# Two stacked recurrences on one core: at a chunk's last step, ScalarE writes GpSimd's copy of the state before it writes half 1 of TensorE's

## The chip, the cores and the metric

The kernel runs on one core of one Trainium2 chip. The engines are TensorE (PE in the rows, its weight loads PEld), VectorE (DVE), ScalarE (ACT), GpSimd (POOL) and SyncE (SP), which starts the DMAs. Each runs its own instructions in its own order, and they wait for each other on semaphores. The metric is device time in microseconds, the median over runs.

## The reference

Two recurrent layers with a residual each, batch 2, 2048 time steps, width 512, all in float32. The inputs are random, the biases are not zero.

```python
def layer(x, h0, Wx, Wh, b):                 # both layers have this form
    xW_t = swapaxes(einsum('ntd,dh->nth', x, Wx) + b, 0, 1)
    def step(prev_h, xw):
        next_h = tanh(prev_h @ Wh + xw)
        return next_h, next_h
    _, h_t = scan(step, h0, xW_t)
    return swapaxes(h_t, 0, 1)
x = x + layer(x, cond, L0_Wx, L0_Wh, L0_b)
x = x + layer(x, cond, L1_Wx, L1_Wh, L1_b)
```

## The kernel before

Features lie on the 128 partitions, in M = 4 blocks; the batch of 2 is the free dimension. Numbers in float32 are split into two float16 parts, HI and LO, and multiplied part by part (S = 2). Time is cut into C = 128 chunks of U = 16 steps.

**What one step takes.** For a layer, TensorE does 32 small matmuls (L454): 4 output blocks by 4 input blocks by 2 parts of the weights, on the state `h_wide`, which holds both parts of the state. VectorE adds the terms up to `z_sum` (L395), once for each half of the width (half 0: blocks 0 and 1, half 1: blocks 2 and 3). ScalarE takes the tanh of each half twice: into the HI part of the next `h_wide` (L317, `h_part` in the code) and in float32 into PSUM (`h_banks`, L319, which signals `tanh_done`). VectorE subtracts HI from that for the LO part (L401), which signals `h_ready`, and TensorE can use the half. A fifth ScalarE instruction, L324, writes the whole state (8 elements a partition) as float32 to `h_chunk` in SBUF for GpSimd, and signals `h_stored`.

**What a chunk takes.** TensorE runs one loop over the chunks (L491): the input projection of layer 1 (`project(1)`, L437, 32 matmuls of 64 columns), then 16 times a step of layer 0 and a step of layer 1 (1024 matmuls, an inner loop of 8 steps at L496), then layer 0's projection of the next chunk (`project(0)`, again 32 matmuls of L437). Layer 1 runs one chunk behind layer 0, so the two layers' steps fill each other's waits. Ahead of `project(1)` TensorE waits for `sum_ready[1]` (L492) and for `x_ready[1]` (L493).

**What GpSimd does.** For each part of four steps, `split_x1` waits until layer 0's states of these steps are stored (L228), and makes layer 1's input from them: x + h as float16 (L229), x + h as float32 (L231), and the LO part from the difference (L234). L234 signals `x_ready[1]`. L236 writes the sum back to X. The fourth part (steps 12 to 15) can start only when step 15 of layer 0 is stored. `add_states` (L242) adds layer 1's states to X, which SyncE stores at intervals.

**What sets the order.** It is written out by hand. ScalarE's loop over a chunk takes layer 0's step u, then layer 1's step u. VectorE's loop (L411) interleaves sums (`total`) and LO parts (`remainder`) of both layers; `remainder(1, 1)` of a step stands behind the first `total` of the next one. Before the loop there is a first turn (`turn` 0) with layer 0 alone, in which the weights of layer 1 are converted too (L300 on ScalarE, L365 on VectorE).

Of the kernel before, what the change touches and what calls it, by code (L numbers as in the profile page):

```python
# [5 lines left out]
def residual_rnn_pair(nc, x_t, cond_t, wx0, wh0, b0, wx1, wh1, b1, out_t):  # L6
# [9 lines left out]
    ACT = mybir.ActivationFunctionType  # L16
# [6 lines left out]
    U = 16  # L23
# [7 lines left out]
    H = 2  # L31
    V = 8
    PARTS = tuple(slice(u, u + 4) for u in range(0, U, 4))
# [5 lines left out]
    WSCALE = 4096.0  # L39
# [13 lines left out]
    with ExitStack() as ctx:  # L53
        def sb(name, shape, dt):
            return ctx.enter_context(nc.sbuf_tensor(name, shape, dt))

        def sem(name):
            return ctx.enter_context(nc.semaphore(name))

        def per_layer(make, name, *args):  # L60
            return [make(f"{name}{l}", *args) for l in L]
# [17 lines left out]
        h_chunk = per_layer(sb, "h_chunk_", [P, M, U, B], fp32)  # L79
        z_sum = [[sb(f"z_sum_{l}_{odd}", [P, M, B], fp32) for odd in range(2)] for l in L]  # L80
# [6 lines left out]
        def h_out(l, h):  # L87
            at = h * BANK + l * MH * B
            return h_banks[:, at:at + MH * B].rearrange("p (m b) -> p m b", m=MH)
# [46 lines left out]
        h_stored = per_layer(sem, "h_stored_")  # L136
        h_ready = [[sem(f"h_ready_{l}_{h}") for h in range(H)] for l in L]
        h_used = [[sem(f"h_used_{l}_{part}") for part in range(len(PARTS))] for l in L]
# [3 lines left out]
        def half(h):  # L142
            return slice(h * MH, (h + 1) * MH)
# [3 lines left out]
        def steps_done(turn, u):  # L147
            return turn * U + (u + 1)
# [14 lines left out]
        @block.sync  # L163
        def _(sp):
            def load_weights(kind, l, w, loaded):

                for h in range(H):
                    sp.dma_start(w_f32[kind, l][:, half(h), :],  # L168
                                 w[l].rearrange("(k p) n -> p k n", p=P)[:, half(h), :]).then_inc(loaded[l][h], 16)

            def load_bias(l):
                for part in range(BPARTS):
                    sp.dma_start(b_f32[l][32 * part:32 * part + M, :],
                                 bias[l].rearrange("(m p) -> m p", p=P)).then_inc(b_loaded[l], 16)

            load_weights("x", 0, wx, wx_loaded)
            sp.dma_start(X[:, 0:FIRST], x_t[:, 0:FIRST]).then_inc(x_first_loaded, 16)
            sp.wait_ge(zeroed, 1)
            load_bias(0)
            sp.dma_start(cond[:, :], cond_t).then_inc(cond_loaded, 16)  # L180
            load_weights("h", 0, wh, wh_loaded)
            load_bias(1)
            load_weights("x", 1, wx, wx_loaded)
            load_weights("h", 1, wh, wh_loaded)
            sp.dma_start(X[:, FIRST:], x_t[:, FIRST:]).then_inc(x_rest_loaded, 16)
            c = 0
            for n in STORES:

                sp.wait_ge(h_used[1][-1], used(1, c + n - 1, len(PARTS) - 1))
                sp.dma_start(out_t[:, c * CW:(c + n) * CW], X[:, c * CW:(c + n) * CW]).then_inc(stored, 16)  # L190
                c += n
            sp.wait_ge(stored, 16 * len(STORES))
# [100 lines left out]
        @block.scalar  # L293
        def _(act):
            def convert_weights(l, kind, k):

                loaded, done = (wx_loaded, wx_hi) if kind == "x" else (wh_loaded, wh_hi)
                if k % MH == 0:
                    act.wait_ge(loaded[l][k // MH], 16)
                nc.scalar.activation(w_part[kind, l][:, k, HI, :], w_f32[kind, l][:, k, :], ACT.Copy,  # L300
                                     scale=WSCALE).then_inc(done[l], 1)

            for kind, k in W_BLOCKS:
                convert_weights(0, kind, k)


            act.wait_ge(cond_loaded, 16)
            act.wait_ge(h0_hi, len(L))
            nc.scalar.activation(h_out(1, 1), cond[:, :].rearrange("p (m b) -> p m b", m=M)[:, half(1), :],
                                 ACT.Copy).then_inc(tanh_done[1][1], U + 1)  # L310

            def step(l, turn, u):

                z = z_sum[l][u % 2]
                for h in range(H):
                    act.wait_ge(sum_ready[l][h], steps_done(turn, u))
                    nc.scalar.activation(h_part[l][(u + 1) % 2][:, half(h), HI, :], z[:, half(h), :], ACT.Tanh,  # L317
                                         scale=1.0 / WSCALE)
                    nc.scalar.activation(h_out(l, h), z[:, half(h), :], ACT.Tanh,  # L319
                                         scale=1.0 / WSCALE).then_inc(tanh_done[l][h], 1)  # L320
                for part, now in enumerate(PARTS):
                    if u == now.start:
                        act.wait_ge(h_used[l][part], steps_done(turn, u))
                nc.scalar.activation(h_chunk[l][:, :, u, :], z[:, :, :], ACT.Tanh,  # L324
                                     scale=1.0 / WSCALE).then_inc(h_stored[l], 1)

            for u in range(U):
                step(0, 0, u)
                if u < len(W_BLOCKS):
                    convert_weights(1, *W_BLOCKS[u])  # L330
            with act.Fori(1, C + 1) as c:
                for u in range(U):
                    step(0, c, u)
                    step(1, c, u)
# [196 lines left out]
```

## Time and profile before

| | us |
|---|---|
| median of 3 runs | 3579.34 (3579.21 to 3579.48) |
| the profiled execution's own time | 3578.24 |
| its span, first to last instruction | 3576.4 |
| TensorE busy | 3555.8 (99%) |
| ScalarE busy | 2765.6 (77%) |
| VectorE busy | 2467.5 (69%) |
| GpSimd busy | 701.0 (20%) |

A matmul's row lasts far longer than the distance to the next matmul's start, since matmuls are pipelined. The busy time of PE is the union of these rows, so TensorE can pause for less than a matmul's length and still be shown as busy without a break. The rows of the weight loads are shorter, and show such a pause better. TensorE's mean granted clock is 1.000 of full speed.

### The profile page before, as it was taken

What the parts mean: (1) busy time and instruction counts of PE and PEld (TensorE: products, weight loads), DVE (VectorE), ACT (ScalarE), POOL (GpSimd) and SP (SyncE); (2) the same over time, 40 slices, a digit from 0 to 9 for tenths busy, and PEclk for the clock granted to TensorE, in tenths of its full rate; (3) what the DMA queues carried; (4) which work ended last, traced back from release to release, by engine and by line L of the source; (5) the groups of instructions that cost most, each with busy time, mean ns of one, the idle gap of its engine ahead of it and who ended that gap; (6) DMA issues with size and microseconds to landing.
All of it is one profiled execution on the core that took longest, in us unless ns stands there. A gap on an engine that the chain in (4) does not pass through costs nothing.

```text
span 3576.4 us, 332694 instructions
## 1 busy us (share of the span) xinstructions
PE 3555.8 (99%) x139842; PEld 3543.3 (99%) x139842; DVE 2467.5 (69%) x16488; ACT 2765.6 (77%) x20578; POOL 701.0 (20%) x2957
## 2 busy tenths in 40 slices
PE   7999999999999999999999999999999999999999
PEld 7999999999999999999999999999999999999999
DVE  6666666666666666666666666666666666666666
ACT  6777777777777777777777777777777777777777
POOL 2211112111211121112111211112111211121111
PEclk9999999999999999999999999999999999999999
DMA  3000000000000000000000000000000000000000
GB/s 142 0 0 0 0 0 0 0 0 0 23 0 0 0 0 0 0 0 0 0 23 0 0 0 0 0 0 0 0 0 23 0 0 0 0 12 0 6 3 3
DMA packets 3962, 21.11 MB, mean 6 GB/s; under 512 B 472, under 2 KB 1008, under 8 KB 3312
## 3 DMA queue, kind: packets, MB, share of 16 engines
q1 hardware_dynamic: 3952, 20.99, 1.5%
q8 instruction: 5, 0.08, 0.0%
q14 instruction: 5, 0.04, 0.0%
HBM read 12.60 MB, written 8.39 MB: 6 GB/s over the span
## 4 chain that ended last, share of the span: by engine, by line
PE 99%; DVE 0%; DMA 0%; ACT 0%; issue 0%; SPq 0%; POOLq 0%; ACTq 0%
PE banks L454 92%; PE banks L437 7%; DMA w_f_x<-wx 0%; DVE w_part_h L365 0%; DVE z_sum L395 0%; DVE w_part_x L365 0%; DVE h_wide L401 0%; ACT h_wide L317 0%; ACT h_banks L319 0%; DVE b_tmp L353 0%; DVE b_rest L358 0%; DVE b_part L356 0%; ACT w_part_x L300 0%; SPq L168 0%; POOLq L53 0%
## 5 line engine op out<-in xcount | busy, mean ns | idle before, releaser
L454 PE MATMUL banks<-h_wide,w_part_h 128*128 128x32 f16 x131584 | 3313.6, 176 | 8.4 <-DVE h_wide L401 7.0
L454 PEld LDWEIGHTS banks<-h_wide,w_part_h 128*128 128x128 f16 x131584 | 3301.9, 96 | 10.3 <-DVE h_wide L401 8.6
L317 ACT ACTIVATE h_wide<-z_sum 128x4 f16<-128x4 f32 x8224 | 1700.4, 207 | 803.9 <-DVE z_sum L395 284.1
L395 DVE TENSOR_REDUCE z_sum<-banks 128x4 f32<-128x24 f32 x8224 | 1499.5, 182 | 946.7 <-PE banks L454 278.9
L401 DVE TENSOR_TENSOR h_wide<-h_banks,h_wide 128x4 f16<-128x4 f32 x8224 | 1294.3, 157 | 155.1 <-ACT h_banks L319 1.6
L319 ACT ACTIVATE h_banks<-z_sum 128x4 f32<-128x4 f32 x8224 | 1301.0, 158 | 0.0
L324 ACT ACTIVATE h_chunk<-z_sum 128x8 f32<-128x8 f32 x4112 | 795.0, 193 | 0.0
L229 POOL TENSOR_TENSOR x_part<-x_next,h_chunk 128x32 f16<-128x32 f32 x512 | 129.1, 252 | 2657.4 <-ACT h_chunk L324 2657.4
L437 PE MATMUL banks<-x_part,w_part_x 128*128 128x64 f16 x8256 | 282.4, 193 | 0.4 <-DVE z_sum L395 0.4
L437 PEld LDWEIGHTS banks<-x_part,w_part_x 128*128 128x128 f16 x8256 | 259.1, 98 | 10.9 <-issue 0.4
L242 POOL TENSOR_TENSOR X<-X,h_chunk 128x32 f32 (+1 forms) x512 | 128.3, 251 | 79.2 <-ACT h_chunk L324 26.0
L234 POOL TENSOR_TENSOR x_part<-x_sum,x_part 128x32 f16<-128x32 f32 x512 | 128.9, 252 | 74.0
L231 POOL TENSOR_TENSOR x_sum<-x_next,h_chunk 128x32 f32<-128x32 f32 x512 | 128.5, 251 | 0.0
L236 POOL COPY X<-x_sum 128x32 f32 (+1 forms) x512 | 107.0, 209 | 0.1
L216 POOL TENSOR_TENSOR x_part<-X,x_part 128x128 f16<-128x128 f16 (+1 forms) x128 | 58.4, 456 | 23.8 <-POOL x_part L214 23.8
L214 POOL CAST x_part<-X 128x128 f16 (+1 forms) x128 | 37.2, 290 | 37.3 <-issue 31.1
L222 POOL COPY x_next<-X 128x128 f32 (+1 forms) x128 | 37.1, 290 | 0.6 <-PE banks L437 0.4
L429 PE MATMUL banks<-b_select,b_part 128*128 128x128 f16 x2 | 0.6, 280 | 9.8 <-DVE b_part L356 9.8
L429 PEld LDWEIGHTS banks<-b_select,b_part 128*128 128x128 f16 x2 | 0.2, 117 | 9.7 <-issue 9.7
L365 DVE SCALAR_TENSOR_TENSOR w_part_x<-w_f_x,w_part_x 128x512 f16<-128x512 f32 x8 | 5.6, 717 | 3.3 <-ACT w_part_x L300 3.2
L300 ACT ACTIVATE w_part_x<-w_f_x 128x512 f16<-128x512 f32 x8 | 4.7, 617 | 2.3 <-DMA w_f_x<-wx 2.3
L300 ACT ACTIVATE w_part_h<-w_f_h 128x512 f16<-128x512 f32 x8 | 4.7, 617 | 1.4 <-DMA w_f_h<-wh 1.4
(19 smaller groups left out, 15.4 us busy)
## 6 DMA issues: line engine op xcount, KB each, us to landing
X<-x_t SPq DMA_DIRECT2D x1, 8064.0 KB, 27.0
out_t<-X SPq DMA_DIRECT2D x3, 2048.0 KB, 7.6
w_f_x<-wx SPq DMA_DIRECT2D x4, 512.0 KB, 4.6
w_f_h<-wh SPq DMA_DIRECT2D x4, 512.0 KB, 5.9
out_t<-X SPq DMA_DIRECT2D x1, 1024.0 KB, 4.4
out_t<-X SPq DMA_DIRECT2D x1, 512.0 KB, 2.8
out_t<-X SPq DMA_DIRECT2D x1, 256.0 KB, 2.0
X<-x_t SPq DMA_DIRECT2D x1, 128.0 KB, 4.2
```

The costliest lines, as they stand in the source:

```text
L229: nc.gpsimd.tensor_tensor(x_part[1][:, :, now, HI, :], x_next[:, :, now, :], h_chunk[0][:, :, now, :], ALU.add).then_inc(x1_sums, 1)
L231: nc.gpsimd.tensor_tensor(x_sum[:, :, now, :], x_next[:, :, now, :], h_chunk[0][:, :, now, :], ALU.add).then_inc(x1_sums, 1)
L234: nc.gpsimd.tensor_tensor(x_part[1][:, :, now, LO, :], x_sum[:, :, now, :], x_part[1][:, :, now, HI, :], ALU.subtract).then_inc(x_ready[1] ...
L236: nc.gpsimd.tensor_copy(chunk(c)[:, :, now, :], x_sum[:, :, now, :]).then_inc(h_used[0][part], U)
L242: nc.gpsimd.tensor_tensor(chunk(c)[:, :, now, :], chunk(c)[:, :, now, :], h_chunk[1][:, :, now, :], ALU.add).then_inc(h_used[1][part], U)
L317: nc.scalar.activation(h_part[l][(u + 1) % 2][:, half(h), HI, :], z[:, half(h), :], ACT.Tanh, scale=1.0 / WSCALE)
L319: nc.scalar.activation(h_out(l, h), z[:, half(h), :], ACT.Tanh, scale=1.0 / WSCALE).then_inc(tanh_done[l][h], 1)
L324: nc.scalar.activation(h_chunk[l][:, :, u, :], z[:, :, :], ACT.Tanh, scale=1.0 / WSCALE).then_inc(h_stored[l], 1)
L395: nc.vector.tensor_reduce(z_sum[l][u % 2][:, half(h), :], z_terms(l, h, u), AX.XY, ALU.add).then_inc(sum_ready[l][h], 1)
L401: nc.vector.tensor_tensor(part[:, half(h), LO, :], h_out(l, h), part[:, half(h), HI, :], ALU.subtract).then_inc(h_ready[l][h], 1)
L437: last = nc.tensor.matmul(xw_terms(l)[:, m, :, 0:S, :], w_part["x", l][:, k, w, m * P:(m + 1) * P], x_part[l][:, k, :, :, :], start=(m, k, ...
L454: last = nc.tensor.matmul(banks[:, at:at + NW], w_part["h", l][:, k, w, m * P:(m + 1) * P], h_wide[l][odd][:, k, :], start=(hk, m % MH, k, ...
```

## The change

`h_chunk`'s activation, with its wait for free buffers, becomes a function `store`. For the steps 0 to 14 of a chunk it is called where it stood, behind both halves. For step 15, of either layer and in the first turn too, it is called within half 1: behind the wait for half 1's sum, ahead of half 1's two activations. No instruction is added or removed.

```diff
+            def store(l, turn, u):
+                for part, now in enumerate(PARTS):
+                    if u == now.start:
+                        act.wait_ge(h_used[l][part], steps_done(turn, u))
+                nc.scalar.activation(h_chunk[l][:, :, u, :], z_sum[l][u % 2][:, :, :], ACT.Tanh,
+                                     scale=1.0 / WSCALE).then_inc(h_stored[l], 1)
+
             def step(l, turn, u):
+                store_first = u == U - 1
                 z = z_sum[l][u % 2]
                 for h in range(H):
                     act.wait_ge(sum_ready[l][h], steps_done(turn, u))
+                    if h == H - 1 and store_first:
+                        store(l, turn, u)
                     nc.scalar.activation(h_part[l][(u + 1) % 2][:, half(h), HI, :], ...)
                     nc.scalar.activation(h_out(l, h), z[:, half(h), :], ...).then_inc(tanh_done[l][h], 1)
-                for part, now in enumerate(PARTS):
-                    if u == now.start:
-                        act.wait_ge(h_used[l][part], steps_done(turn, u))
-                nc.scalar.activation(h_chunk[l][:, :, u, :], z[:, :, :], ACT.Tanh,
-                                     scale=1.0 / WSCALE).then_inc(h_stored[l], 1)
+                if not store_first:
+                    store(l, turn, u)
```

The order on ScalarE at step 15, the end of its loop's body, before (`sum_ready_0_1` is the sum of layer 0, half 1):

```order
L317 ACTIVATE h_wide_0<-z_sum_1 128x2x2 [waits sum_ready_0_0]
L319 ACTIVATE h_banks<-z_sum_1 128x4
L317 ACTIVATE h_wide_0<-z_sum_1 128x2x2 [waits sum_ready_0_1]
L319 ACTIVATE h_banks<-z_sum_1 128x4
L324 ACTIVATE h_chunk<-z_sum_1 128x4x2
L317 ACTIVATE h_wide_0<-z_sum_1 128x2x2 [waits sum_ready_1_0]
L319 ACTIVATE h_banks<-z_sum_1 128x4
L317 ACTIVATE h_wide_0<-z_sum_1 128x2x2 [waits sum_ready_1_1]
L319 ACTIVATE h_banks<-z_sum_1 128x4
L324 ACTIVATE h_chunk<-z_sum_1 128x4x2
```

The same place in the changed kernel, where L328, L330 and L316 are the lines that were L317, L319 and L324:

```order
L328 ACTIVATE h_wide_0<-z_sum_1 128x2x2 [waits sum_ready_0_0]
L330 ACTIVATE h_banks<-z_sum_1 128x4
L316 ACTIVATE h_chunk<-z_sum_1 128x4x2 [waits sum_ready_0_1]
L328 ACTIVATE h_wide_0<-z_sum_1 128x2x2
L330 ACTIVATE h_banks<-z_sum_1 128x4
L328 ACTIVATE h_wide_0<-z_sum_1 128x2x2 [waits sum_ready_1_0]
L330 ACTIVATE h_banks<-z_sum_1 128x4
L316 ACTIVATE h_chunk<-z_sum_1 128x4x2 [waits sum_ready_1_1]
L328 ACTIVATE h_wide_0<-z_sum_1 128x2x2
L330 ACTIVATE h_banks<-z_sum_1 128x4
```

The `h_chunk` activation has gone two places up in each layer's group, and has taken over the wait for half 1's sum.

## Rows read from the trace of the kernel before

**Rows 1.** The page: costliest groups (busy us, mean ns, idle before, releaser).
```profile
L454 PE MATMUL banks<-h_wide,w_part_h 128*128 128x32 f16 x131584 | 3313.6, 176 | 8.4 <-DVE h_wide L401 7.0
L324 ACT ACTIVATE h_chunk<-z_sum 128x8 f32<-128x8 f32 x4112 | 795.0, 193 | 0.0
L437 PE MATMUL banks<-x_part,w_part_x 128*128 128x64 f16 x8256 | 282.4, 193 | 0.4 <-DVE z_sum L395 0.4
```

**Rows 2.** The chain that ended last, 64 to 125 us (start, us, what).
```profile
66.02 2.03 PE banks L437 x64
68.04 25.59 PE banks L454 x1024
93.64 2.03 PE banks L437 x64
95.66 25.59 PE banks L454 x1024
```

**Rows 3.** Timeline at the kernel's end (start, us, what): `project(0)` alone, last stores.
```profile
3573.18 1.09 PE L437 MATMUL banks<-x_part,w_part_x 128*128 128x64 f16 x32
...
3573.79 0.19 ACT L324 ACTIVATE h_chunk<-z_sum 128x8 f32<-128x8 f32 x1
3574.26 0.25 POOL L242 TENSOR_TENSOR X<-X,h_chunk 128x32 f32<-128x32 f32 x1 [6.15 <-ACT h_chunk L324]
```

**Rows 4.** Groups of instructions between 68.04 and 3547.74 us.
```profile
L437 PEld LDWEIGHTS banks<-x_part,w_part_x 128*128 128x128 f16 x8064 | 251.4, 98 | 10.3
```

**Rows 5.** Busy time in stretches of one chunk's border (stretch, length, each engine).
```profile
148.72:149.70 0.98, 0.98 (x38) 0.97 (x34) 0.48 (x4) 0.67 (x6) 0.75 (x4) 1.00 0.00 0
149.70:149.78 0.08, 0.08 (x4) 0.01 (x1) 0.00 (x0) 0.00 (x0) 0.08 (x1) 1.00 0.00 0
149.78:150.76 0.98, 0.98 (x35) 0.98 (x34) 0.00 (x0) 0.00 (x0) 0.62 (x4) 1.00 0.00 0
```

**Rows 6.** Timeline of the same border.
```profile
148.32 0.21 ACT L317 ACTIVATE h_wide<-z_sum 128x4 f16<-128x4 f32 x1
...
148.44 0.16 ACT L319 ACTIVATE h_banks<-z_sum 128x4 f32<-128x4 f32 x1
148.53 0.19 ACT L324 ACTIVATE h_chunk<-z_sum 128x8 f32<-128x8 f32 x1
...
148.71 0.15 DVE L401 TENSOR_TENSOR h_wide<-h_banks,h_wide 128x4 f16<-128x4 f32 x1
...
148.80 0.25 POOL L229 TENSOR_TENSOR x_part<-x_next,h_chunk 128x32 f16<-128x32 f32 x1 [5.39 <-ACT h_chunk L324]
...
148.91 0.18 DVE L395 TENSOR_REDUCE z_sum<-banks 128x4 f32<-128x24 f32 x1
149.24 0.16 ACT L319 ACTIVATE h_banks<-z_sum 128x4 f32<-128x4 f32 x1
...
149.40 0.25 POOL L234 TENSOR_TENSOR x_part<-x_sum,x_part 128x32 f16<-128x32 f32 x1
```

**Rows 7.** Timeline behind that border: the next chunk's first sums and LO part.
```profile
151.43 0.18 DVE L395 TENSOR_REDUCE z_sum<-banks 128x4 f32<-128x24 f32 x1 [2.14 <-PE banks L454]
151.53 0.15 DVE L401 TENSOR_TENSOR h_wide<-h_banks,h_wide 128x4 f16<-128x4 f32 x1
```

**Rows 8.** Timeline in the first turn, 24.3 to 25.4 us.
```profile
24.34 0.19 ACT L324 ACTIVATE h_chunk<-z_sum 128x8 f32<-128x8 f32 x1
24.44 0.61 ACT L300 ACTIVATE w_part_h<-w_f_h 128x512 f16<-128x512 f32 x1
24.51 0.68 DVE L365 SCALAR_TENSOR_TENSOR w_part_h<-w_f_h,w_part_h 128x512 f16<-128x512 f32 x1
24.61 0.69 POOL L229 TENSOR_TENSOR x_part<-x_next,h_chunk 128x32 f16<-128x32 f32 x1 [4.55 <-ACT h_chunk L324]
```

**Rows 9.** All instructions of L229 (duration ns min/median/max).
```profile
L229 POOL TENSOR_TENSOR x_part<-x_next,h_chunk x512: 249/250/693, 18.7 to 3545.6; 128x32 f16<-128x32 f32 x171
```

## The prediction

> **What bounds the kernel now.** I read the page's costliest groups first. TensorE's two groups fill the span, and the idle time shown before them is 8.4 us, nearly all in the first turn, and 0.4 us [rows 1]. By that page TensorE never waits in the loop, and an edit on ScalarE could bring nothing. But a matmul's row lasts 176 or 193 ns while they start 25 to 29 ns apart, so pauses below some 150 ns are not seen there. So I looked at the period of a chunk. The chain of waits is made of equal pieces: 1024 state matmuls in 25.59 us, which is 25.0 ns each with nothing left over, and between them 64 projection matmuls in 2.03 us [rows 2]. These 64 are too slow. At the kernel's end 32 of them stand alone in 1.09 us, the last one's own 193 ns included [rows 1, 3]: (1090 - 193) / 31 = 28.9 ns from start to start, so 29 ns, and 64 of them would need 1.86 us. Some 0.16 us a chunk is a wait.
>
> The weight loads show where it lies. At the border near 149 us they are busy for 0.97 of 0.98 us, then for 0.01 of 0.08 us, then again for all of 0.98 us [rows 5]. The hole begins 0.98 us after the projections began, which is after 32 of them (32 x 29 ns = 0.93, plus the last load's length): between `project(0)` and `project(1)`. It is there in each chunk: over the 126 borders between 68.04 and 3547.74 us the idle time before L437's loads is 10.3 us, 82 ns each [rows 4]. A load lasts 98 ns, and without a wait the next starts 29 ns after it, so the delay is 82 + 98 - 29 = 151 ns a border, in agreement with the 0.16 us of the chain.
>
> What ends the wait must be `x_ready[1]`. In the timeline of the border, L234, which signals it, starts at 149.40 and ends at 149.65, and the loads go on at about 149.77 [rows 5, 6]. The other semaphore waited for there, layer 1's last sum, comes from an L395 that ended at 149.09 (148.91 + 0.18) [rows 6]. Back from L234: L229 starts at 148.80, after an idle time of 5.39 us that ScalarE's L324 ended, and L324 ran from 148.53 to 148.72 [rows 6]. So every chunk ends in the chain half 1's sum, ScalarE (half 1's L317 and L319, then L324), GpSimd (L229, L231, L234), TensorE.
>
> **The change, step by step.** The step is one L324 for each layer and chunk, moved past two activations; nothing is added.
>
> *Layer 0, the store.* It now starts where half 1's L317 stood: half 1's sum released that one, and releases the store now. Before, the L324 started at 148.53. The L317 in its way started 0.12 us ahead of its L319 (at 148.32 and 148.44) [rows 6], so the store starts at 148.32 and all that follows from it comes 0.21 us earlier: L229 at 148.59, L234 from 149.19 to 149.44, and TensorE could go on at 149.77 - 0.21 = 149.56. By its own pace it is due 0.15 us before 149.77, at 149.62. So 0.21 us covers the 0.15 us, with 0.06 us to spare, and the whole delay goes. What is late next is nothing: TensorE's own rate.
>
> *Layer 0, half 1's state.* L317 and L319 move back by what the store holds ScalarE. The loop shows no instruction right behind a store, but the first turn does: L324 starts at 24.34 and the next activation at 24.44 [rows 8], so 0.10 us (the far bound is the store's whole 0.193 us [rows 1]). I take 0.10. L319 then ends at 148.44 + 0.10 + 0.16 = 148.70, and VectorE's L401, queued at 148.71 anyway [rows 6], hardly moves. With 0.193 us it starts at about 148.82 and ends at 148.97, and layer 1's last sum behind it (148.91) is 0.06 us late: 149.15 is still 0.47 us ahead of the 149.62 at which TensorE wants it. TensorE needs this state itself only behind both projections. Cost: 0 at either bound.
>
> *Layer 1.* Half 1's state comes 0.10 (at most 0.193) us later: L319 at 149.24 [rows 6] becomes 149.34 to 149.43, and ends by 149.59. The LO part that waits for it, the next chunk's first L401, stands in VectorE's order behind a sum that starts at 151.43, and itself starts at 151.53 [rows 7]: 1.9 us of cover, 1.8 once the border is 0.15 us shorter. Cost 0. Layer 1's store is earlier by 0.21 us, which matters only at the kernel's end: L324 at 3573.79, L242 at 3574.26 and the last store's DMA behind it [rows 3], so 0.2 us once.
>
> *The first turn.* Its border has `project(0)`, the bias and then `project(1)`, and is not among those that repeat; I give it 0, with 0 to 0.2 us as bounds.
>
> *Sum.* The loop has 127 borders from `project(0)` to `project(1)` (128 passes, the first one enters from the first turn): 127 x 0.151 = 19.2 us, and 0.2 us at the end: 19.4. The profiled execution's 3578.24 becomes 3558.8, its span 3576.4 becomes 3557.0. The median of the runs stands 1.1 us above the profiled execution: 3579.34 - 19.4 = **3559.9 us**. With the end points of the two measures of the wait (0.151 from the loads, 0.17 from 2.03 - 1.86) the sum is 19.4 to 21.8, so 3557.5 to 3559.9; the loads' measure is the finer, an average over 126.
>
> **A rule that speaks against it.** GpSimd's chain now runs at another phase against VectorE. Rows show that this can hurt: in the first turn an L229 took 0.69 us, ending 0.11 us after an L365 of VectorE that ran from 24.51 to 25.19 [rows 8], against a median of 250 ns [rows 9]. What L365 has that L401 and L395 in the loop have not is two inputs in SBUF (L401 reads `h_banks`, which is PSUM). The Trainium skill, "SBUF — State Buffer", section "Who interferes with whom", says that VectorE and GpSimd share a pair of ports as an exclusive lock, which a VectorE instruction takes when both its inputs are in SBUF or it runs in a two-port mode. By that rule the loop's instructions stay clear, and the trace agrees: a median of 250 ns over 512 [rows 9] while VectorE runs all the time. It gives the slower rival below its mechanism.
>
> **Rivals.**
>
> *A, the whole wait goes:* above. 3559.9, own range 3557.5 to 3561.5. Chance 0.83.
>
> *B, part of the wait stays.* TensorE comes to the border over the loop's branch, and the trace has no border without the wait, so the branch's own cost may lie just under it. For it: the margin is only 0.06 us. Against it: the inner loop's branch lies in the middle of the 1024 state matmuls, which leave no time for it at 25.0 ns each [rows 2]. Half the wait left is 127 x 0.075 = 9.6 us less gain: 3569.5; anything between A and C can come. Chance 0.08.
>
> *C, nothing reaches TensorE.* The hole is the branch's or the sum's and `x_ready[1]` ends near it by chance. Against: L234's end, plus 0.12 us for the signal and the first load, is the hole's end. Only the 0.2 us at the kernel's end would come: 3579.1. Chance 0.04.
>
> *D, half 1's state becomes the wait,* if its 1.8 us of cover is not what it seems: at most 0.10 us a border, 127 x 0.10 = 12.7 us, leaves a gain of 6.7: 3572.6. Chance 0.01.
>
> *E, the slower side: GpSimd's chain collides with VectorE at its new phase.* A blocked L229 costs 0.69 - 0.25 = 0.44 us [rows 8, 9]. Against the 0.21 us won that leaves 0.23 us a border: 127 x 0.23 = 29 us, 3608.5. It is slower from a blocking of 0.21 us on. For it: the shift in phase. Against it: the other three parts of each chunk run L229 at other phases, and the median is 250 [rows 9]. Chance 0.04.
>
> **How the numbers follow.** Faster by over 0.2% (7.2 us, about what a measurement of this kernel can tell from no change): A, B in most of its width, so 0.90. Within 0.2%: C, D and the rest of B, 0.06. Slower: E, 0.04. The range has A whole and the near third of B: 3557.5 to 3564.0.
>
> **What will show it.** Between two runs of 1024 state matmuls the chain has 1.86 to 1.88 us of L437 instead of 2.03. The idle time before L437's loads, 10.3 us over the loop, falls to nearly 0. At a border GpSimd's L229 starts 0.21 us sooner against the start of the projections, and half 1's L317 and L319 come about 0.10 us later. The 1024 state matmuls stay at 25.59 us. I am wrong if a hole stays in the loads (B or C), if L229 or L234 at the border lasts over 0.25 us (E), or if state matmuls show idle time at the start of a chunk (D).

## The result and the profile after

| | before | changed |
|---|---|---|
| median, us | 3579.33 (3578.70 to 3580.19, 6 runs) | 3559.75 (3559.55 to 3560.43, 6 runs) |
| ratio | | 0.9946, interval 0.9936 to 0.9957 |
| profiled execution, span | 3578.24, 3576.4 | 3559.78, 3558.0 |
| mean granted clock | 1.000 | 0.997 |

The change makes the kernel 19.6 us faster; 19.4 had been forecast. The lower mean clock of the changed kernel is no difference in the loop: its profile has a record of the clock for the first turn and that of the kernel before has none. In both, the 32 matmuls of `project(0)` in front of the loop last 1.87 us (1.09 at the kernel's end [rows 3]), so both were at the slow clock there.

The chain of waits between 64 and 125 us in the changed kernel, where L445 is the projections' line and L462 the state matmuls' (start, us, what). It answers to [rows 2].

```profile
66.62 1.87 PE banks L445 x64
68.50 25.59 PE banks L462 x1024
94.09 1.87 PE banks L445 x64
95.96 25.59 PE banks L462 x1024
```

The state matmuls still take 25.59 us, and the projections 1.87 instead of 2.03. That is what 64 of them need at 29 ns each: nothing is left to win between them. From border to border it is now 27.47 us (94.09 - 66.62), before 27.62 (93.64 - 66.02), 0.15 us less.

The page's groups for the projections, matmuls and weight loads (busy us, mean ns, idle before):

```profile
L445 PE MATMUL banks<-x_part,w_part_x 128*128 128x64 f16 x8256 | 264.1, 193 | 0.4 <-DVE z_sum L403 0.4
L445 PEld LDWEIGHTS banks<-x_part,w_part_x 128*128 128x128 f16 x8256 | 251.2, 98 | 0.5 <-issue 0.4
```

The loads' group on the page of the kernel before was:

```profile
L437 PEld LDWEIGHTS banks<-x_part,w_part_x 128*128 128x128 f16 x8256 | 259.1, 98 | 10.9 <-issue 0.4
```

The matmuls' idle time reads 0.4 us in both kernels [rows 1]. The group that shows the change is the weight loads', whose idle time falls from 10.9 to 0.5 us. The busy time of the matmuls fell, by 18.3 us (282.4 in [rows 1], 264.1 now): part of what was shown as work had been a pause under the tail of a matmul's row. The loads hide small pauses too, those below 98 - 29 = 69 ns, so the 0.5 us alone doesn't say that the whole wait is gone; the 1.87 us does, and so do the starts of the single matmuls. From the last matmul of `project(0)` to the first of `project(1)` it was 183 ns in the mean over the loop's 127 borders. It is now 29 or 30 ns in 113 of them, which is the matmuls' own distance, and 45 in the other 14; what holds those 14 stays open.

The timeline of one border (L328, L330 and L316 are the lines that were L317, L319 and L324; L409 was L401). It answers to [rows 6].

```profile
93.36 0.16 ACT L330 ACTIVATE h_banks<-z_sum 128x4 f32<-128x4 f32 x1
93.54 0.21 ACT L316 ACTIVATE h_chunk<-z_sum 128x8 f32<-128x8 f32 x1
...
93.66 0.19 ACT L328 ACTIVATE h_wide<-z_sum 128x4 f16<-128x4 f32 x1
93.75 0.16 ACT L330 ACTIVATE h_banks<-z_sum 128x4 f32<-128x4 f32 x1
...
93.83 0.25 POOL L229 TENSOR_TENSOR x_part<-x_next,h_chunk 128x32 f16<-128x32 f32 x1 [5.20 <-ACT h_chunk L316]
93.91 1.93 PEld L445 LDWEIGHTS banks<-x_part,w_part_x 128*128 128x128 f16 x64
...
93.94 0.16 DVE L409 TENSOR_TENSOR h_wide<-h_banks,h_wide 128x4 f16<-128x4 f32 x1
...
94.44 0.25 POOL L234 TENSOR_TENSOR x_part<-x_sum,x_part 128x32 f16<-128x32 f32 x1
```

The 64 weight loads are one piece now. GpSimd's L229 starts 0.11 us ahead of the projections' matmuls, which start at 93.94; before it started at 148.80, 0.08 us behind the 148.72 at which they began [rows 5, 6]. That is the shift of 0.19 us. Two forecasts were a little off: half 1's L328 follows the store after 0.12 us, not 0.10, and the store itself, which now comes behind a wait, has a row of 0.21 us instead of 0.19.

At the end of the kernel layer 1's store has also moved (it answers to [rows 3]):

```profile
3554.92 1.09 PE L445 MATMUL banks<-x_part,w_part_x 128*128 128x64 f16 x32
...
3555.32 0.21 ACT L316 ACTIVATE h_chunk<-z_sum 128x8 f32<-128x8 f32 x1
...
3555.80 0.25 POOL L242 TENSOR_TENSOR X<-X,h_chunk 128x32 f32<-128x32 f32 x1 [5.96 <-ACT h_chunk L316]
```

L242 starts 0.88 us after the last projections began; before it was 1.08 us (3574.26 - 3573.18) [rows 3]. This is the 0.2 us at the end.

One thing went against the change in this execution, and does not come with it: the changed kernel with a memset, below, has it not. The first border between two passes of the loop begins at 66.62 us instead of 66.02 [rows 2] (66.05 with the memset). The stretch from 38 to 40 us shows it, first in the kernel before, then in the changed one (stretch, length, each engine with its number of rows, then the granted clock):

```profile
38.00:40.00 2.00, 2.00 (x69) 2.00 (x66) 0.09 (x1) 0.00 (x0) 0.94 (x3) 1.00 0.01 4
```

```profile
38.00:40.00 2.00, 2.00 (x46) 2.00 (x44) 0.00 (x0) 0.00 (x0) 0.75 (x2) 0.50 0.00 0
```

In the changed kernel TensorE was still at 1.2 GHz there (granted 0.50), behind a first turn in which it waits in each step, and got 46 matmuls into the stretch instead of 69. So this profile's loop won more than its span shows: from that border to the end 3576.4 - 66.0 = 3510.4 us became 3558.0 - 66.6 = 3491.4, a gain of 19.0 us, while the span shows 18.4.

### The profile page after: what moved, and what is told of

The parts are those of the page before. It is cut to its first block, busy times and chain, and to the rows that moved or that the text cites. A ratio compares the mean times of both kernels' runs of the same rounds, so it can differ in the third digit from the quotient of the medians.

```text
span 3558.0 us, 332694 instructions
## 1 busy us (share of the span) xinstructions
PE 3537.4 (99%) x139842; PEld 3535.4 (99%) x139842; DVE 2475.2 (70%) x16488; ACT 2757.2 (77%) x20578; POOL 701.1 (20%) x2957
## 4 chain that ended last, share of the span: by engine, by line
PE 99%; DVE 0%; DMA 0%; ACT 0%; issue 0%; SPq 0%; POOLq 0%
PE banks L462 92%; PE banks L445 7%; DMA w_f_x<-wx 0%; DVE w_part_h L373 0%; DVE z_sum L403 0%; DVE w_part_x L373 0%; DVE h_wide L409 0%; ACT h_wide L328 0%; DVE b_tmp L361 0%; DVE b_rest L366 0%; ACT h_banks L330 0%; DVE b_part L364 0%; ACT w_part_x L300 0%; SPq L168 0%; POOLq L53 0%
## 5 line engine op out<-in xcount | busy, mean ns | idle before, releaser
L462 PE MATMUL banks<-h_wide,w_part_h 128*128 128x32 f16 x131584 | 3313.5, 176 | 8.6 <-DVE h_wide L409 7.1
L462 PEld LDWEIGHTS banks<-h_wide,w_part_h 128*128 128x128 f16 x131584 | 3301.9, 96 | 10.4 <-DVE h_wide L409 8.7
L328 ACT ACTIVATE h_wide<-z_sum 128x4 f16<-128x4 f32 x8224 | 1694.2, 206 | 785.9 <-DVE z_sum L403 269.7
L409 DVE TENSOR_TENSOR h_wide<-h_banks,h_wide 128x4 f16<-128x4 f32 x8224 | 1297.7, 158 | 153.8 <-ACT h_banks L330 1.3
L330 ACT ACTIVATE h_banks<-z_sum 128x4 f32<-128x4 f32 x8224 | 1300.6, 158 | 0.0
L316 ACT ACTIVATE h_chunk<-z_sum 128x8 f32<-128x8 f32 x4112 | 798.6, 194 | 7.6
L229 POOL TENSOR_TENSOR x_part<-x_next,h_chunk 128x32 f16<-128x32 f32 x512 | 129.3, 252 | 2638.4 <-ACT h_chunk L316 2638.4
L445 PE MATMUL banks<-x_part,w_part_x 128*128 128x64 f16 x8256 | 264.1, 193 | 0.4 <-DVE z_sum L403 0.4
L445 PEld LDWEIGHTS banks<-x_part,w_part_x 128*128 128x128 f16 x8256 | 251.2, 98 | 0.5 <-issue 0.4
L242 POOL TENSOR_TENSOR X<-X,h_chunk 128x32 f32 (+1 forms) x512 | 128.5, 251 | 79.1 <-ACT h_chunk L316 25.9
L234 POOL TENSOR_TENSOR x_part<-x_sum,x_part 128x32 f16<-128x32 f32 x512 | 128.6, 251 | 74.0
L437 PE MATMUL banks<-b_select,b_part 128*128 128x128 f16 x2 | 0.6, 280 | 9.7 <-DVE b_part L364 9.7
L437 PEld LDWEIGHTS banks<-b_select,b_part 128*128 128x128 f16 x2 | 0.2, 117 | 9.6 <-issue 9.6
```

The lines of the kernel that those rows point to most:

```text
L229: nc.gpsimd.tensor_tensor(x_part[1][:, :, now, HI, :], x_next[:, :, now, :], h_chunk[0][:, :, now, :], ALU.add).then_inc(x1_sums, 1)
L234: nc.gpsimd.tensor_tensor(x_part[1][:, :, now, LO, :], x_sum[:, :, now, :], x_part[1][:, :, now, HI, :], ALU.subtract).then_inc(x_ready[1] ...
L242: nc.gpsimd.tensor_tensor(chunk(c)[:, :, now, :], chunk(c)[:, :, now, :], h_chunk[1][:, :, now, :], ALU.add).then_inc(h_used[1][part], U)
L316: nc.scalar.activation(h_chunk[l][:, :, u, :], z_sum[l][u % 2][:, :, :], ACT.Tanh, scale=1.0 / WSCALE).then_inc(h_stored[l], 1)
L409: nc.vector.tensor_tensor(part[:, half(h), LO, :], h_out(l, h), part[:, half(h), HI, :], ALU.subtract).then_inc(h_ready[l][h], 1)
L445: last = nc.tensor.matmul(xw_terms(l)[:, m, :, 0:S, :], w_part["x", l][:, k, w, m * P:(m + 1) * P], x_part[l][:, k, :, :, :], start=(m, k, ...
```

## The experiments

Two theories stood against each other. The first: TensorE waited between `project(0)` and `project(1)` for `x_ready[1]`, through layer 0's store and GpSimd. The second: the hole had another cause (the branch of the loop, layer 1's last sum), or a part of the gain comes from layer 1's half of the edit.

### Layer 0 alone, layer 1 alone

```diff
-                store_first = u == U - 1
+                store_first = u == U - 1 and l == 0      # the second kernel: l == 1
```

Expected for layer 0 alone:

> Store first at step 15 for layer 0 alone. Theory (TensorE waited at the chunk's border for x_ready[1], whose chain begins with layer 0's store): 127 x 0.151 = 19.2 us of the 19.6 come, 3560.0 us, the idle time before the projections' loads near 0. Rival (layer 1's store or the order of both matters): a good part of the gain is missing, 3570 or so.

Expected for layer 1 alone:

> Store first at step 15 for layer 1 alone. Theory: only the 0.2 us at the kernel's end, 3579.1 us, and the idle time before the projections' loads stays at about 10.3 us. Rival (layer 1's store matters): 3570 us or less.

Layer 0 alone took 3560.65 us (3559.66 to 3560.80), ratio 0.9948 (0.9934 to 0.9962). Layer 1 alone took 3578.99 us (3578.39 to 3579.85), ratio 0.9999 (0.9990 to 1.0008), against 3579.22 for the kernel before. The loads' group of each, first layer 0 alone:

```profile
L445 PEld LDWEIGHTS banks<-x_part,w_part_x 128*128 128x128 f16 x8256 | 251.2, 98 | 0.5 <-issue 0.4
```

and layer 1 alone:

```profile
L445 PEld LDWEIGHTS banks<-x_part,w_part_x 128*128 128x128 f16 x8256 | 259.7, 98 | 11.2 <-issue 0.4
```

Layer 0 alone brings 18.6 us, where 19.2 had been expected; its border has 1.88 us, and from the border at 66.80 to the end of its span it takes 3558.4 - 66.8 = 3491.6 us, as the changed kernel does (3491.4). The hole goes with layer 0's store and stays without it. The 0.2 us of layer 1's store is too small for these medians; only the timeline above shows it.

### The store between half 1's two activations

```diff
                     act.wait_ge(sum_ready[l][h], steps_done(turn, u))
-                    if h == H - 1 and store_first:
-                        store(l, turn, u)
                     nc.scalar.activation(h_part[l][(u + 1) % 2][:, half(h), HI, :], ...)
+                    if h == H - 1 and store_first:
+                        store(l, turn, u)
                     nc.scalar.activation(h_out(l, h), ...).then_inc(tanh_done[l][h], 1)
```

> At step 15 the store stands between half 1's two activations, so it moves by one activation, about 0.10 us, not 0.21. Theory: the hole of 0.151 us a border shrinks by 0.10 to about 0.05: 127 x 0.05 = 6.4 us are left, 3566 us. Rival (the hole is the branch's own): no gain in proportion to the shift, 3560 or 3579 us.

Measured: 3567.18 us (3566.83 to 3568.12), ratio 0.9967 (0.9955 to 0.9979). A border in its chain of waits:

```profile
95.29 1.93 PE banks L445 x64
97.22 25.59 PE banks L462 x1024
```

1.93 us lies between 1.87 and 2.03: half the shift removes a little over half the wait, since the full shift had some to spare. 127 x 0.06 = 7.6 us left over the changed kernel, and measured are 7.4 (3567.18 - 3559.75); 3566 had been expected. The page of this kernel shows 0.5 us of idle time before the loads, as that of the changed one: this pause is under a load's row, and only the chain and the starts of the matmuls (90 ns from `project(0)` to `project(1)`) show it. The gain follows the shift of the store; the branch as the cause of the hole would not.

### A measured delay in GpSimd's chain

In the changed kernel and in the one before, one or two memsets of one element a partition are put into the fourth part:

```diff
                 nc.gpsimd.tensor_tensor(x_part[1][:, :, now, HI, :], ...)          # L229
+                if part == len(PARTS) - 1:
+                    for extra in range(1):                                         # or 2
+                        nc.gpsimd.memset(idle[:, extra:extra + 1], 0.0)
                 nc.gpsimd.tensor_tensor(x_sum[:, :, now, :], ...)                  # L231
```

Expected with one in the kernel before:

> The kernel before with one such memset. There nothing is spare, so the whole of its 0.06 to 0.10 us is paid at each border: 127 x 0.08 = 10 us, 3589.5 us (3587 to 3592). Rival (the hole at the border was not the wait for x_ready[1]): 3579.3 us.

Expected with one in the changed kernel:

> The changed kernel with one small memset more on GpSimd, between L229 and L231 of a chunk's fourth part (no data of the kernel in it), which makes the chain to x_ready[1] some 0.06 to 0.10 us longer. Theory (the store has 0.06 us to spare at the border): up to 0.04 us a border comes back as a wait, 127 x 0.02 = 3 us, 3563 us (3560 to 3565). Rival (the chain is long off the path, the branch alone bounds): 3559.8 us.

Expected with two in the changed kernel:

> The changed kernel with two such memsets. The chain is 0.12 to 0.20 us longer, and of that all but the spare 0.06 us is waited for: 127 x 0.10 = 13 us, 3572 us (3567 to 3578).

| | us | ratio to before (3578.78) |
|---|---|---|
| before, one memset | 3584.20 (3583.43 to 3584.88) | 1.0015 (1.0006 to 1.0024) |
| changed, one memset | 3559.66 (3558.85 to 3560.02) | 0.9946 (0.9933 to 0.9960) |
| changed, two memsets | 3564.15 (3563.26 to 3564.28) | 0.9959 (0.9945 to 0.9973) |

The page of the kernel before with one memset (L441 is the projections' line) shows what one costs:

```profile
L441 PE MATMUL banks<-x_part,w_part_x 128*128 128x64 f16 x8256 | 283.9, 193 | 4.0 <-DVE z_sum L399 0.4
L441 PEld LDWEIGHTS banks<-x_part,w_part_x 128*128 128x128 f16 x8256 | 259.4, 98 | 15.7 <-issue 0.4
```

The loads' idle time was 10.9 us on the page of the kernel before (its row: `L437 PEld ... | 259.1, 98 | 10.9 <-issue 0.4`), so a memset makes the hole (15.7 - 10.9) / 127 = 38 ns longer, and the medians say 5.42 / 127 = 43 ns. I had put it at 60 to 100 ns, and no row stood behind that; so all three forecasts are missed: 3587 to 3592 us here, 3560 to 3565 and 3567 to 3578 for the changed kernel with one and with two. With 38 ns the theory gives 127 x 0.038 = 4.8 us here. The matmuls' own idle time now reads 4.0 instead of 0.4: the pause has just outgrown a matmul's row, and begins to show there.

In the changed kernel the first memset costs nothing that the medians tell (3559.66), the second 4.49 us, 35 ns a border. The 3559.66 falls on the number of the rival, by which the chain is long off the path (3559.8); it is the second memset that rules the rival out. A border's chain with one, then with two:

```profile
93.52 1.89 PE banks L449 x64
95.41 25.59 PE banks L466 x1024
```

```profile
93.27 1.91 PE banks L449 x64
95.18 25.59 PE banks L466 x1024
```

Two memsets are 76 ns by the loads' measure, 35 are paid, so the change leaves some 40 ns to spare at the border.

The starts of the matmuls say the same more sharply. For the loop's borders, in ns: the mean distance from the start of `project(0)`'s last matmul to that of `project(1)`'s first, and from the end of L234 (its successor in each kernel) to that first matmul, in most borders:

| | last to first | L234's end to first |
|---|---|---|
| before | 183 | 146 |
| layer 1 alone | 186 | 146 |
| before, one memset | 222 | 146 |
| store between the two activations | 90 | 147 |
| changed, two memsets | 66 | 146 |
| changed, one memset | 33 | 145 |
| changed | 31 | 180 |

Wherever TensorE waits, its next matmul starts 145 to 147 ns behind L234's end, whatever the length of the pause. That settles the releaser. In the changed kernel it starts 180 ns behind, so 34 ns are spare; the first memset takes them up and costs 4 ns a border, the second costs 33. Together the kernels show that before the change what was added to GpSimd's chain was paid at each of the 127 borders, and that behind it the chain is just off the path.

### The store first at every step

```diff
-                store_first = u == U - 1
+                store_first = True
```

> Store first at every step of both layers. Half 1's state is then about 0.12 us later in all 16 steps, where no projection covers it. If the steps have slack for it: as the changed kernel, 3560 us. If they have not, TensorE waits up to 0.12 us in each of 4096 halves' steps: at the most 490 us longer; I expect no wait, since L401 for half 1 stood behind a sum of the other layer in VectorE's order, and L401 for layer 1's half 1 waits for a sum of the next step.

Measured: 3561.49 us (3560.49 to 3561.82), ratio 0.9951 (0.9937 to 0.9964). In the loop it is as the changed kernel, and its 1.7 us are lost ahead of it. Its chain:

```profile
68.51 1.87 PE banks L445 x64
70.38 25.59 PE banks L462 x1024
```

The 1024 state matmuls stay at 25.59 us though half 1's activations are later in each step. In the kernel before, half 1's LO part had time to spare behind ScalarE, since it stood behind a sum in VectorE's order: L401 at 148.71 started 0.11 us behind the end of its L319 (148.44 + 0.16) [rows 6]. The store takes up that time. A timeline from this kernel,

```profile
108.71 0.15 ACT L330 ACTIVATE h_banks<-z_sum 128x4 f32<-128x4 f32 x1
108.78 0.18 DVE L403 TENSOR_REDUCE z_sum<-banks 128x4 f32<-128x24 f32 x1
108.89 0.16 DVE L409 TENSOR_TENSOR h_wide<-h_banks,h_wide 128x4 f16<-128x4 f32 x1
```

has L409 0.03 us behind the end of its L330 (108.71 + 0.15), the distance that nearly all L409 of this kernel's loop have, and 0.11 us behind the sum ahead of it; in the kernel before that was 0.10 (148.61 and 148.71, the latter in [rows 6]). So ScalarE now sets the pace of the LO part, but makes it only some 0.01 us later, and TensorE doesn't wait for that. It was close: a store that held ScalarE longer would have made every step's LO part late.

The border that begins at 66.62 in the changed kernel begins at 68.51 here, 1.9 us later. In the first turn layer 0 runs alone, TensorE waits for L409 in each step, and a store ahead of it is on the path. `project(0)` behind the first turn starts at, first in this kernel, then in the changed one:

```profile
37.55 1.87 PE L445 MATMUL banks<-x_part,w_part_x 128*128 128x64 f16 x32 [0.37 <-DVE z_sum L403]
```

```profile
36.17 1.87 PE L445 MATMUL banks<-x_part,w_part_x 128*128 128x64 f16 x32 [0.36 <-DVE z_sum L403]
```

That is 1.4 us of the 1.9, and in the other seven kernels it starts between 36.2 and 36.5. The other 0.5 us come behind it, where the clock rises at different times. So to move the store only where projections follow is not needed for the loop, but it is right for the first turn.

## Why the prediction was right

**The wait was there, and of the size read.** 0.151 us a border from the idle time of the loads; the border became 0.15 to 0.16 us shorter (2.03 to 1.87, 27.62 to 27.47; in the mean over the loop a period of 27.617 us became 27.468). The span was forecast at 3557.0 and is 3558.0: 0.6 us of that is the later start of the loop's first border, the rest is 127 x 0.002 and rounding. That the medians come within 0.2 us of the forecast is in part luck, since the six runs spread over 1.5 us before and 0.9 us now. The coarser measure (2.03 - 1.86 = 0.17) was rightly left aside.

**Its cause.** That `x_ready[1]` ends it was inferred from L234's end beside the loads' start, since the page names no releaser for this pause. Layer 0 alone, the store between the two activations and the memset in the kernel before show it from three sides, and the constant 146 ns from L234's end to the next matmul names it.

**The shift covers it.** 0.21 us was forecast, 0.19 us is seen at GpSimd, and the margin is 0.03 to 0.04 us, not 0.06. It was the step nearest to failing: had ScalarE held the store 0.06 us longer, a few us of the gain would have been missing (127 x 0.02 = 2.5, an estimate).

**Half 1's states cost nothing.** They come 0.12 us later where 0.10 was taken, inside the bounds; L409 at the border is 0.00 us behind the start of the projections (93.94 both) where L401 was 0.01 us ahead (148.71 and 148.72) [rows 5, 6]. The kernel with the store first at every step shows that even without the projections' cover the loop would not have paid, though there with nothing to spare.

**The end.** 0.2 us forecast, 0.2 seen. The first turn: 0 was taken, and 0 came. From the start of `project(0)` to the first state matmul its border takes 3.49 us in the changed kernel (36.17 to 39.66) and as much with layer 0's store where it had been (layer 1 alone, 36.45 to 39.94); in both the 32 matmuls of `project(1)` last 1.9 us there, so the clock was the same.

**The rivals.** B (the branch's own cost remains) was the live one. It did not come: 29 ns from `project(0)`'s last matmul to `project(1)`'s first leave nothing for the branch. That the loads are one piece of 64 would not have told, since they are so with half the shift too, where 61 ns of wait are left. How near the branch lies to the border's pace remains open, for no kernel here had the chain to `x_ready[1]` far out of the way. (Its 127 x 0.075 is 9.5 us, not 9.6; nothing hangs on it.) E (GpSimd's chain collides with VectorE) did not come: in the changed kernel L229 has a mean of 252 ns over all 512, L234 251. (VectorE is busy for 69% of the span, not all the time, as I had written.) D would have made the 1024 state matmuls longer, and they stay at 25.59 us.

## What to carry to other kernels

An engine that the page shows as 99% busy can still wait: compare the distance from start to start of its pipelined instructions in a stretch with the same kind alone elsewhere, and look at the idle time of the shorter rows beside them. These hide small pauses as well, here those below 69 ns, so to see a wait gone compare the distances again, not the idle time. Follow such a pause back through every engine; here a ScalarE instruction whose own engine was idle a quarter of the time, and whose reader was idle for 5 us before it, was on the path once a chunk. Then order the last instructions ahead of a border by who is waited for first, and check the margin by putting a small known delay into the chain.

## What the runs showed of the hardware that was not expected

- A GpSimd memset of one element a partition between two other GpSimd instructions made a chain only 38 ns longer (35 to 43 by the medians).
- A ScalarE activation of 8 elements a partition that had waited took 0.21 us, and 0.19 us queued behind others; the next activation began 0.12 us after it in the first case, 0.10 in the second ([rows 8], before an activation of another size).
- A TensorE that waited in this chain started its next matmul 145 to 147 ns behind the end of the GpSimd instruction that released it, in six kernels with pauses from 4 to 193 ns.
- TensorE rises to its full clock at another moment behind the first turn from one execution to the next (46 against 69 matmuls in the same 2 us). The first border between two passes of the loop began 0.6 us later in the changed kernel's profile than in that of the kernel before, and anywhere from 65.77 to 67.77 us over all kernels but the one with the store first at every step. This is of the size of the spread between runs, and a reason to measure a loop's gain from border to border.
